# Moving the scaling of row maxima from VectorE to GpSimd in the last attention core

### What is the reference?

```python
q = rope(x @ Wq, pos)          # 4 x 512 x 32 heads x 16
k = rope(ctx @ Wk, ctx_pos)
s = einsum("bqhd,bkhd->bhqk", q, k) * 16 ** -0.5
p = softmax(s, axis=-1)
a = einsum("bhqk,bkhd->bqhd", p, v)
```

### What was edited?

For the last core (`rope` is true) the scaling of a group's maxima is issued by GpSimd. Its loop now goes through the groups, and loads of batches 2 and 3 stand behind the scalings of groups 9 and 17. The loop stands after `output_weights()`. VectorE, at the first maximum of a group, waits until the scaling of two groups before has been done. The first attention core keeps its scaling on VectorE.

```diff
+        def scaled_rows(engine, ops, g):
+            engine.wait_ge(max_done, (g + 1) * NMG)
+            if g >= 2:
+                engine.wait_ge(rows_T, g - 1)
+            src = nmax[:, g % 2, :, :, 0].rearrange("p j (c two) -> p j c two", two=2) if rope else nmax[:, g % 2]
+            ops.tensor_scalar(mx[:, g % 2].rearrange("p j (two c) -> p j c two", two=2), src, -1.0 / SM, None,
+                              ALU.mult).then_inc(m_ready, 1)
...
                 spread(1)
                 load_values(2)
                 output_weights()
-                for b in range(2, B):
-                    pool.wait_ge(sT_done, (b - 1) * UB)
-                    load(b)
-                    spread(b)
-                    if b + 1 < B:
-                        load_values(b + 1)
+                for G in range(TG):
+                    scaled_rows(pool, g, G)
+                    b = (G - 1) // NG + 1
+                    if G % NG == 1 and 2 <= b < B:
+                        pool.wait_ge(sT_done, (b - 1) * UB)
+                        load(b)
+                        spread(b)
+                        if b + 1 < B:
+                            load_values(b + 1)
...
             def maximum(m):
                 g, j, i = of_maximum(m)
                 dve.wait_ge(s_done, m + 1)
+                if rope and m % NMG == 0 and g >= 2:
+                    dve.wait_ge(m_ready, g - 1)
...
-                if m == TM - 1:
-                    rows(TG - 1)
-                elif m % NMG == 0 and m:
-                    rows(m // NMG - 1)
-
-            def rows(g):
-                dve.wait_ge(max_done, (g + 1) * NMG)
-                if g >= 2:
-                    dve.wait_ge(rows_T, g - 1)
-                src = nmax[:, g % 2, :, :, 0].rearrange("p j (c two) -> p j c two", two=2) if rope else nmax[:, g % 2]
-                v.tensor_scalar(mx[:, g % 2].rearrange("p j (two c) -> p j c two", two=2), src, -1.0 / SM, None,
-                                ALU.mult).then_inc(m_ready, 1)
+                if m == TM - 1 and not rope:
+                    scaled_rows(dve, v, TG - 1)
+                elif m % NMG == 0 and m and not rope:
+                    scaled_rows(dve, v, m // NMG - 1)
```

### What did one profiled run look like?

How to read it: one execution, slowest core, us unless ns; L and a number is a source line. 1 busy time by engine, 2 the same in 40 slices (tenths; PEclk the granted TensorE clock), 3 DMA queues, 4 the chain that set the end, 5 groups by cost and what they waited for, 6 DMA issues and landing times. The chain is left out here.

```text
span 3181.2 us, 40940 instructions
## 1 busy us (share of the span) xinstructions
PE 2462.9 (77%) x14030; PEld 1173.9 (37%) x14030; DVE 2189.4 (69%) x3435; ACT 1618.2 (51%) x2246; POOL 1120.6 (35%) x807
## 2 busy tenths in 40 slices
PE   2987998899969935676675599937888889797992
PEld 1541332444434301222223477724512222344661
DVE  6656775445456898999996666655588888446664
ACT  2553554154332755555542355535557777433773
POOL 5675766011001235666662222135541000002444
PEclk9987999899979957898896799968989999998996
DMA  3632220220000000000001577743622100313997
GB/s 127 197 152 76 84 84 28 96 86 1 1 4 12 1 0 1 0 0 0 0 0 54 185 241 242 236 132 123 225 103 81 54 15 15 107 41 124 318 298 237
DMA packets 161700, 300.72 MB, mean 95 GB/s; under 512 B 33539, under 2 KB 79375, under 8 KB 159622
## 3 DMA queue, kind: packets, MB, share of 16 engines
q1 hardware_dynamic: 138646, 219.23, 19.8%
q0 software_dynamic: 22896, 79.44, 8.4%
HBM read 206.08 MB, written 92.27 MB: 94 GB/s over the span
## 5 line engine op out<-in xcount | busy, mean ns | idle before, releaser
L1831 DVE TENSOR_REDUCE ac_nmax<-ac_M 128x1 f32<-128x512 f32 (+1 forms) x768 | 492.0, 677 | 93.3 <-PE ac_M L1664 88.9
L1813 ACT ACTIVATE ac_PT<-ac_S 128x1024 f32<-128x1024 f32 x384 | 388.3, 1021 | 205.7 <-PE ac_S L1691 171.2
L3404 POOL TENSOR_TENSOR sc_hc<-sc_h,sc_cs 128x1024 f32<-128x1024 f32 x128 | 300.6, 2355 | 157.1 <-DVE sc_h L3519 101.5
L3519 DVE TENSOR_TENSOR_SCAN sc_h<-sc_dA,sc_dB 128x1024 f32<-128x1024 f32 x128 | 292.1, 2282 | 12.3 <-ACT sc_dA L3485 12.3
L3439 PE MATMUL sc_y<-sc_hc,ident 128*128 128x512 f32 x512 | 257.6, 630 | 18.1 <-DVE x_res L3535 15.8
L3485 ACT ACTIVATE sc_dA<-ss_delta,sc_A 128x511 f32<-128x511 f32 x256 | 166.0, 682 | 29.5 <-DVE sc_h L3519 28.7
L3417 PE MATMUL sc_b<-ss_bc,sc_sel 128*128 128x512 f16 x128 | 54.6, 426 | 152.2 <-DVE sc_dB L3511 120.6
L3490 ACT ACTIVATE sc_cs<-sc_c 128x512 f32<-128x512 f32 x128 | 76.2, 596 | 184.0 <-POOL sc_hc L3404 181.0
L3511 DVE TENSOR_TENSOR sc_dB<-ss_du,sc_b 128x1024 f32<-128x1024 f32 x128 | 156.1, 1220 | 17.7 <-PE sc_b L3417 7.1
L730 DVE SCALAR_TENSOR_TENSOR mo_up16l<-mo_up,mo_up16h 128x1408 f16<-128x1408 f32 (+1 forms) x77 | 112.6, 1464 | 70.4 <-ACT mo_up16h L670 70.3
L1664 PE MATMUL ac_M<-KT,QT 64*128 64x512 f16 (+1 forms) x384 | 135.8, 429 | 31.9 <-DVE ac_nmax L1831 17.2
(11 more groups left out here) (607 smaller groups left out, 6044.9 us busy)
## 6 DMA issues: line engine op xcount, KB each, us to landing
keys_t<-ap_kto SPq DMA_DIRECT2D x32, 512.0 KB, 2.7
queries_t<-ap_qto SPq DMA_DIRECT2D x32, 512.0 KB, 2.7
mo_up<-in_w_gate SPq DMA_DIRECT2D x23, 704.0 KB, 5.2
mo_up<-in_w_up SPq DMA_DIRECT2D x23, 704.0 KB, 6.6
mo_up<-in_exp_up SPq DMA_DIRECT2D x31, 512.0 KB
mo_dn<-in_exp_down SPq DMA_DIRECT2D x31, 512.0 KB
slot_results_last<-mo_o SPq DMA_DIRECT2D x31, 512.0 KB
mo_dn<-in_w_down SPq DMA_DIRECT2D x23, 512.0 KB
```

Source lines behind the costliest of these rows:

```text
L1813: nc.scalar.activation(PT[:, n % PTB, :, :], psS[:, 2 * (n % 2):2 * (n % 2) + 2, :], ACT.Exp, scale=SCALE / (SQK * SQK)).then_inc(exp_done, 1)
L1831: last = v.tensor_reduce(out[:, :, 0], sc[:, 0:MAIN], AX.X, ALU.max)
L3404: nc.gpsimd.tensor_tensor(hc[:, m % RC, :, :], h[:, m % RH, :, :], cs[:, m % 2, :].unsqueeze(1).to_broadcast([P, W, S]), ALU.mult).then_in ...
L3519: nc.vector.tensor_tensor_scan(h[:, m % RH, :, :].rearrange("p c s -> p (c s)"), dA[:, m % 2, :, :].rearrange("p c s -> p (c s)"), dB[:, m ...
```

### What were the times without the change?

| What | Value |
|---|---|
| median of three runs | 3179.85 us (3178.35 to 3181.95) |
| profiled execution, time / span | 3182.9 / 3181.2 us |
| 2306 to 2705 us (the changed core): PE / DVE / ACT / POOL busy | 352.44 / 343.83 / 281.68 / 49.05 us |
| 2550 to 2600 us (steady part): PE / DVE / ACT / POOL busy | 45.11 / 43.56 / 38.04 / 0.00 us |
| a GpSimd TENSOR_SCALAR, 128x16 f32 to f16 (elsewhere in the program) | 313 and 330 ns |

### What happened to the run time?

Slower: a run takes 0.98% more time than it did.

The changed kernel takes 3211.89 us (median of six runs, 3208.1 to 3215.78) against 3180.97 us before (six runs, 3178.35 to 3182.76): ratio 1.0098, 95% interval 1.0085 to 1.0111. It is 30.9 us slower. Its profiled execution has a span of 3214.0 us.

What follows compares the result with a forecast made beforehand. The prediction took the steady core as a TensorE and VectorE loop over three PSUM banks, about 12 us a group. It summed 38.7 + 0.3 - 4.5 - 1 = 33.5 us onto 3179.85, about 3213.5 us, range 3206 to 3221.

Steps and rivals of the forecast that it cites:

- Group 0's transposes come 38.7 us late, since GpSimd's first scaling stands behind all of its other work: Stage start: GpSimd reaches its first scaling only after V tiles and output weights, so TensorE's transposes start 38.7 us late.
- Nothing useful fills the gap: Stage start: VectorE has only four maxima beyond group 0 while TensorE stands, so everything behind shifts by the 38.7 us.
- 0.3 us more for a lower clock on resuming: After the wait at group 0: an allowance of 0.3 us for a lower clock on resuming.
- Two long scalings vanish, worth 2.3 us each: Loads of later batches: VectorE scalings of 2.66 and 2.30 us beside GpSimd's work vanish, saving 4.5 us together.
- 1 us from 30 scalings taken off VectorE: Steady loop: about 0.05 us a group off VectorE, 1 us over the stage if half reaches TensorE.
- The loads start some 3 us later, unharmed: Loads of later batches: they start some 3 us later, which the run ahead of 34 maxima covers.
- The rival: Stage start: GpSimd's scalings run early enough beside the weights, only 5.5 us savings count, 3174.4 us; chance of faster 0.03.

### Why was the prediction right, and which of its terms were off?

The forecast was 3213.5 us, slower; 3211.89 us was measured. The main cause is the order of GpSimd's own work: its scaling of the first group's maxima stands behind the V tiles and the output weights, and TensorE waits 39.51 us for it where it had waited 0.94 us. The numbers for the stage below run from the core's first score matmul to the last group's row copy. With the first four groups scaled by VectorE again, and all others by GpSimd, the program took 3170.46 us against 3178.62 us before. With the weights alone moved from ahead of the first scaling, TensorE's wait was 9.99 us and the program took 3179.48 us, against 3178.62 us before.

- **Group 0's transposes come 38.7 us late, since GpSimd's first scaling stands behind all of its other work.** Right: 38.56 us, from 12.48 to 51.04 us behind the stage's first score matmul. GpSimd's last weight instruction ends at 2365.51, its scaling starts at 2365.60, the transposes at 2365.90: 0.39 us, where 0.4 had been reckoned. The delay could be read from the old trace, since GpSimd's work ahead of the new instruction kept its length: 44.79 us from the first MEMSET of V to the end of the last weight instruction, 44.84 before. No wait in it ends with TensorE.
- **Nothing useful fills the gap.** Right: TensorE works in order and stops at the transposes after 20 score matmuls for maxima; VectorE idles 39.54 us behind it. The 14 maxima that follow take 7.97 us as before.
- **0.3 us more for a lower clock on resuming.** Near in size, and partly by luck: the term had no working behind it. From ScalarE's copy of group 0's row to that of group 8's it was 97.18 us before and 97.40 us after, 0.22 us more; no run separates the clock in it. In both kernels the granted clock was at 0.50 (1.2 GHz) in this start already. By the means over 4 us it rose about 14 us behind the transposes before and 16 us behind them now, so the pause had little to take away.
- **Two long scalings vanish, worth 2.3 us each.** In the kernel before, two scalings on VectorE took 2.66 and 2.30 us in place of 0.17, each until a copy on GpSimd of 1.90 us had ended, and held up the next maximum. The mechanism was right; this is the term that was mis-sized. The three steps (from one group's row copy to the next) around the first load went from 39.70 to 36.00 us, those around the second from 39.19 to 35.99: 3.70 and 3.20, together 6.9 us, not 4.5. I had counted the hold of VectorE alone. Behind each hold TensorE's granted clock fell, to a mean of 0.57 and 0.63 over 4 us, and the group after the one with the hold took 13.18 and 13.04 us in place of 12.01. There eight matmuls with V took 1.93 and 1.91 us in place of 1.06, and VectorE waited 2.03 and 1.70 us for scores in place of 0.82. So about 2.5 and 2.1 us are the hold and 1.2 and 1.0 us the slower clock behind it, by the trace; no run changed the clock alone. With all scalings left on VectorE and only the loads moved away from them the stage was 6.68 us shorter than before (the program 3173.32 us against 3178.62), and with only the copy of V moved 6.87 us (3172.56 us).
- **1 us from 30 scalings taken off VectorE.** This step failed: nothing came of it. Over eleven steps (groups 19 to 30) a step was 12.007 us before and 12.002 us after. A scaling delayed the next maximum by 0.05 us, but VectorE waits for TensorE's scores anyway within the same group: 0.22 us four maxima later in the changed kernel, a wait that is gone in the kernel before, and 0.81 and 0.82 us another four later. So the 0.05 us only shortened a wait. The next pair of score matmuls came 2.28 us after the group's first maximum in both kernels (2557.52 to 2559.80 before, 2592.89 to 2595.17 after).
- **The loads start some 3 us later, unharmed.** It was 4.3 us for the first (9.06 against 4.79 us behind group 8's row copy), and unharmed: every step near the loads is 11.99 to 12.01 us.

The sum of the stage is 38.56 + 0.22 - 6.9 = 31.88 us, and the whole program measured 30.9 us. The forecast's 33.5 us was close partly because two errors, 2.4 us too little gained at the loads and 1 us too much in the loop, stand against each other. The rival, in which GpSimd's scalings run early enough beside the weights for 3174.4 us, did not happen; the run with the first four groups on VectorE shows what it would have been worth: a ratio of 0.9977 to before (0.9968 to 0.9987), and a stage 7.06 us shorter where I had reckoned 5.5.

On the holds, the Trainium skill's page "SBUF — State Buffer", section "Who interferes with whom", says that VectorE and GpSimd share one pair of ports as an exclusive lock, that a tensor_scalar can take it in the modes that use two ports, and that a tensor_reduce never does on this chip. The traces agree: reductions ran at 0.62 us each through GpSimd's copy of 1.90 us, while a scaling beside that copy took 2.66 us in place of 0.17. The page also says that whoever issues first gets the pair for the whole instruction and that the other waits. At group 0 in the kernel before the trace agrees: the copy was first, at 2321.26, and the scaling of 2322.23 ended with it (2323.18 against 2323.15). At the load the scaling began at 2431.21, ahead of the copy at 2431.93, and ended only with it; it had begun beside the issue of a DMA. That GpSimd keeps the ports from the issue into a copy that follows at once would fit, but no run shows in which order they were granted.

### What carries over to other kernels?

When work moves to an idle engine, look up what stands ahead of the new instruction in that engine's order at its first use, not only at its mean load: here GpSimd was idle for nearly the whole stage and busy exactly when the first result was due. Taking an operation of 0.05 us a group off an engine brought nothing here, since the engine waits for its partner again within the same group. A short VectorE scaling that meets a GpSimd copy can cost much more than its own length; here moving the copy or the loads by a few us gained about as much as moving the scalings (6.87 and 6.68 against 7.06 us).

### What did the runs show of the hardware that was not expected?

- A scaling of 2.66 us on VectorE cost 3.70 us in all: 2.5 us directly and 1.2 us since TensorE's granted clock fell behind it (0.57 over the next 4 us) after TensorE had worked 1.92 us of the 4 us before. After the pause of 39.51 us that clock stood at 0.50, as it had without the pause in the kernel before, and it came back some 16 us behind the transposes against 14 before: 0.22 us lost in all.
- A longer record is not always a cost: the scaling of 0.70 us beside the issue of a DMA let the next maximum start after 0.07 us, while the scaling of 2.66 us let it start after 2.58 us (2433.79 less 2431.21). The difference is GpSimd's copy: in the run with 0.70 us nothing but that copy had been moved.
